# A graph attention kernel whose opening is reordered and whose loops over pairs are written out

## The diff under test

- x and adj: the first two adjacency tiles come in four transfers of 1024 columns (0.5 MB) each, in place of two halves. The order was x0, x1, adj half, x2, x3, rest; it is x0, adj q0, x1, adj q1, x2, x3, rest. GpSimd waits for each quarter by itself.
- TensorE warms up with 8 fp32 matmuls in place of 10 transposes, and does 4 more between the transposes of the first and second x quarter.
- PE, ACT and DVE have all pairs written out in place of a loop over pairs 2 to 15; GpSimd and SP keep their loops.
- The high and low parts of the third x quarter and the second xw split move from ahead of the first masked pass of tile 0 into the steps of the first pair.

```diff
--- before.py
+++ after.py
@@ -147,7 +147,7 @@
         xwT_begun = sem("xwT_begun")
         xwT_hi_ready = sem("xwT_hi_ready")
         xwT_split = sem("xwT_split")
-        adj_begun = [sem(f"adj_begun{s}") for s in range(2)]
+        adj_begun = [[sem(f"adj_begun{s}{c}") for c in range(QUARTERS - 1)] for s in range(2)]
         bias_ready = sem("bias_ready")
         passed = sem("passed")
 
@@ -250,7 +250,6 @@
 
         def over_pairs(eng, pair, peeled, drained=2):
 
-
             for j in range(peeled):
                 pair(j)
             with eng.Fori(peeled, PAIRS) as j:
@@ -258,6 +257,11 @@
             for j in range(PAIRS, PAIRS + drained):
                 pair(j)
 
+        def written_out(pair, drained=2):
+
+            for j in range(PAIRS + drained):
+                pair(j)
+
         def set_up_ps(c):
 
             return work_ps[:, 2 * (c % 2):2 * (c % 2) + 2, :].rearrange("p a b -> p (a b)")
@@ -267,7 +271,8 @@
 
             eng.sem_inc(passed, 1)
 
-        WARM_UP = 10
+        WARM_UP = 8
+        KEEP_WARM = 4
 
         HEAD = 1
         HEAD_RELU_LAG = 2
@@ -295,13 +300,20 @@
         @block.sync
         def _(sp):
             n = TILES // QUARTERS
+
+            def begin_adj(s, c):
+                cols = slice(HALF * c, HALF * c + HALF)
+                sp.dma_start(adj[:, s, cols], adj_rows[s, :, 0, cols])\
+                    .then_inc(adj_begun[s][c] if c < QUARTERS - 1 else adj_loaded[s], 16)
+
             for c in range(QUARTERS):
                 sp.dma_start(x[:, n * c:n * c + n, :], x_rows[:, n // 2 * c:n // 2 * c + n // 2, :, :]).then_inc(x_loaded[c], 16)
-                if c == 1:
-                    sp.dma_start(adj[:, 0, 0:N // 2], adj_rows[0, :, 0, 0:N // 2]).then_inc(adj_begun[0], 16)
-            sp.dma_start(adj[:, 0, N // 2:N], adj_rows[0, :, 0, N // 2:N]).then_inc(adj_loaded[0], 16)
-            sp.dma_start(adj[:, 1, 0:N // 2], adj_rows[1, :, 0, 0:N // 2]).then_inc(adj_begun[1], 16)
-            sp.dma_start(adj[:, 1, N // 2:N], adj_rows[1, :, 0, N // 2:N]).then_inc(adj_loaded[1], 16)
+                if c < 2:
+                    begin_adj(0, c)
+            for c in range(2, QUARTERS):
+                begin_adj(0, c)
+            for c in range(QUARTERS):
+                begin_adj(1, c)
 
             STORE_LAG = 5
 
@@ -352,8 +364,8 @@
 
             def make_mask(i, s, c):
                 cols = slice(HALF * c, HALF * c + HALF)
-                if first(i, 2) and c < 2:
-                    pool.wait_ge(adj_begun[s], 16)
+                if first(i, 2) and c < QUARTERS - 1:
+                    pool.wait_ge(adj_begun[s][c], 16)
                 elif c == 0 or first(i, 2):
                     pool.wait_ge(adj_loaded[s], 8 * (i - s) + 16)
                 if not first(i, 2):
@@ -446,8 +458,10 @@
 
             pe.wait_ge(ident_ready, 1)
             for k in range(WARM_UP):
-                nc.tensor.transpose(score_ps[:, 1, 0:P], ident[:, :], ident[:, :])
+                nc.tensor.matmul(score_ps[:, 1, 0:P], ident[:, :], ident[:, :], start=True, stop=True)
             make_xT(0)
+            for k in range(KEEP_WARM):
+                nc.tensor.matmul(score_ps[:, 1, 0:P], ident[:, :], ident[:, :], start=True, stop=True)
             make_xT(1)
 
             def scores(j, r):
@@ -565,7 +579,7 @@
                         nc.tensor.transpose(score_ps[:, 0, 0:P], flag_wide[:, :], ident[:, :]).then_inc(flag_turned, 1)
                     mix(j, r)
 
-            over_pairs(pe, pair, peeled=2)
+            written_out(pair)
 
             pe.wait_ge(flag_ready, 1)
             general = pe.value_load(flag_word[0:1, 0:1], min_val=0, max_val=1)
@@ -642,8 +656,6 @@
             x_high(1)
             xwT_high(0)
             xT_high(1)
-            x_high(2)
-            xwT_high(1)
 
             def do_head_relu(j, r):
 
@@ -738,12 +750,14 @@
                     if isinstance(j, int) and j == 0 and r == 9:
                         xwT_high(2)
                         xwT_high(3)
+                    if isinstance(j, int) and j == 0 and r == 2:
+                        xwT_high(1)
                     if isinstance(j, int) and j == 0 and r in (3, 5):
                         xT_high(2 + r // 4)
-                    if isinstance(j, int) and j == 0 and r == 7:
-                        x_high(3)
-
-            over_pairs(act, pair, peeled=2)
+                    if isinstance(j, int) and j == 0 and r in (5, 7):
+                        x_high(r // 2)
+
+            written_out(pair)
 
             act.wait_ge(flag_ready, 1)
             general = act.value_load(flag_word[0:1, 0:1], min_val=0, max_val=1)
@@ -816,8 +830,6 @@
             do_x_low(1)
             split_xwT(0)
             split_xT(1)
-            do_x_low(2)
-            split_xwT(1)
 
             def do_low(j, r):
                 off, g = back_t(j, r, LO_LAG)
@@ -1015,10 +1027,12 @@
                     do_masked(j, r)
                     do_max(j, r, 1)
                     do_last_leaky(j, r)
+                    if isinstance(j, int) and j == 0 and r == 3:
+                        split_xwT(1)
                     if isinstance(j, int) and j == 0 and r in (4, 6):
                         split_xT(r // 2)
-                    if isinstance(j, int) and j == 0 and r == 8:
-                        do_x_low(3)
+                    if isinstance(j, int) and j == 0 and r in (8, 10):
+                        do_x_low(r // 2 - 2)
                     if isinstance(j, int) and j == 0 and r == 11:
                         split_xwT(3)
                     if isinstance(j, int) and j == 1 and r in X_RANGE_AT:
@@ -1032,7 +1046,7 @@
                     if isinstance(j, int) and j == 0 and r == 9:
                         split_xwT(2)
 
-            over_pairs(dve, pair, peeled=2)
+            written_out(pair)
 
             dve.wait_ge(flag_ready, 1)
             general = dve.value_load(flag_word[0:1, 0:1], min_val=0, max_val=1)
```

## What the kernel has to compute

```
hw = hidden[None, :, :] * W[:, None, :]
e = einsum('knd,md->knm', hw, hidden) + b[:, None, None]
e = leaky_relu(e, negative_slope=0.2)
alpha = where(adj == 1, e[0], -9e15)      # also 2, 3, 4 for heads 1 to 3
alpha = softmax(alpha, axis=-1) @ hidden
return layernorm(x + alpha)               # x: 4096x128, adj: 4096x4096 int32
```

## The kernel as it stood

| | |
|---|---|
| time, median of 3 (lowest, highest) | 482.97 us (482.79, 483.24) |
| profiled execution: its own time | 482.95 us |
| profiled execution: span | 481.1 us |
| granted TensorE clock, mean | 0.997 |
| TensorE busy | 464.2 us, 96% |
| DVE busy | 434.5 us, 90% |
| ScalarE (ACT) busy | 438.5 us, 91% |
| GpSimd (POOL) busy | 394.5 us, 82% |
| chain that ended last | PE 86%, DVE 7%, issue 3%, POOL, ACT and DMA 1% each |
| instructions | 12945 |
| DMA | 71.51 MB |

### Profiler output for the unedited kernel

The page is one execution under the profiler, slowest core; times in us unless marked ns, Lnnn a source line. Parts: engine busy times, 40 slices in busy tenths (PEclk is TensorE's granted clock), DMA queues, the critical chain, the costliest instruction groups (busy, mean ns, idle before and its releaser), DMA issues.

```text
span 481.1 us, 12945 instructions
## 1 busy us (share of the span) xinstructions
PE 464.2 (96%) x3891; PEld 359.5 (75%) x3891; DVE 434.5 (90%) x859; ACT 438.5 (91%) x558; POOL 394.5 (82%) x327
## 2 busy tenths in 40 slices
PE   6889999999999999999999999999999999999984
PEld 5457777777777777777777777777777777777773
DVE  5989999999999999999999999999999999999984
ACT  5898999999999999999999999999999999999991
POOL 1768888988888898888889888888988888898720
PEclk9999999999999999999999999999999999999998
DMA  7954423344443334444333444333444433340000
GB/s 255 408 211 177 166 81 138 158 180 174 180 150 104 133 158 180 174 180 144 105 132 163 180 174 180 138 113 127 168 179 175 180 136 108 132 169 5 2 7 21
DMA packets 12304, 71.51 MB, mean 149 GB/s; under 512 B 1792, under 2 KB 7936, under 8 KB 7936
## 3 DMA queue, kind: packets, MB, share of 16 engines
q1 hardware_dynamic: 11616, 71.31, 39.5%
q10 hardware_dynamic: 672, 0.00, 0.1%
HBM read 69.21 MB, written 2.10 MB: 148 GB/s over the span
## 4 chain that ended last, share of the span: by engine, by line
PE 86%; DVE 7%; issue 3%; POOL 1%; ACT 1%; DMA 1%; POOLq 0%; DVEq 0%; ACTq 0%
PE work_ps L548 22%; PE work_ps L521 21%; PE work_ps L550 11%; PE score_ps L470 10%; PE score_ps L479 10%; PE score_ps L471 10%; DVE probT_lo L830 2%; DVE probs L877 2%; POOL probs L368 1%; DMA x<-in_x 1%; DVE xwT_lo L786 1%; DVE xT_lo L777 1%; DVE probs L845 1%; DVE xparts L794 0%; ACT xwT_hi L627 0%
## 5 line engine op out<-in xcount | busy, mean ns | idle before, releaser
L368 POOL TENSOR_TENSOR probs<-probs,relu 128x1024 f32<-128x1024 f32 x93 | 220.3, 2368 | 45.6 <-ACT relu L679 44.7
L548 PE MATMUL work_ps<-xparts,probT_hi 128*128 128x257 f16 x1024 | 196.0, 274 | 1.4 <-DVE y L937 0.6
L830 DVE SCALAR_TENSOR_TENSOR probT_lo<-work_ps,probT_hi 128x512 f16<-128x512 f32 x256 | 174.5, 682 | 23.8 <-ACT probT_hi L716 23.2
L550 PE MATMUL work_ps<-xparts,probT_lo 128*128 128x129 f16 x1024 | 184.0, 218 | 0.0
L716 ACT ACTIVATE probT_hi<-work_ps 128x512 f16<-128x512 f32 x256 | 152.4, 596 | 27.7 <-PE work_ps L521 11.1
L521 PEld LDWEIGHTS work_ps<-ident,probs 128*128 128x128 f32 x1024 | 126.7, 140 | 48.6 <-issue 1.6
L362 POOL TENSOR_SCALAR mask<-adj 128x1024 bf16<-128x1024 int32 x128 | 149.3, 1167 | 14.8 <-DMA adj<-in_adj 12.5
L521 PE MATMUL work_ps<-ident,probs 128*128 128x128 f32 x1024 | 153.4, 273 | 1.0 <-DVE probT_lo L830 1.0
L705 ACT ACTIVATE probs<-probs,shift 128x1024 f32<-128x1024 f32 x128 | 146.4, 1144 | 0.1
L679 ACT ACTIVATE relu<-probs,relu_bias 128x1024 f32<-128x1024 f32 x124 | 141.8, 1144 | 0.0
L877 DVE CUSTOM_DVE_ANT_0 probs<-score_ps,mask,chunk_max 128x1024 f32<-128x1024 f32 x93 | 118.6, 1275 | 8.1 <-issue 8.0
(11 more groups left out here) (67 smaller groups left out, 195.1 us busy)
## 6 DMA issues: line engine op xcount, KB each, us to landing
adj<-in_adj SPq DMA_DIRECT2D x30, 2048.0 KB, 7.3
adj<-in_adj SPq DMA_DIRECT2D x4, 1024.0 KB, 12.9
x<-in_x SPq DMA_DIRECT2D x4, 512.0 KB, 8.5
out<-normed SPq DMA_DIRECT2D x32, 64.0 KB, 1.5
w_col<-in_L_gnn_W ACTq DMA_DIRECT2D x1, 2.0 KB, 4.6
b_all<-in_L_gnn_b ACTq DMA_DIRECT2D x1, 2.0 KB, 6.6
```

What stands on the lines that cost most here:

```text
L368: nc.gpsimd.tensor_tensor(part, part, relu[:, c % 2, :], ALU.add).then_inc(leaky_ready, 1)
L548: nc.tensor.matmul(mixed_ps[:, 0:2 * D + 1], hi, xparts[:, m, 0:2 * D + 1], start=(m == 0), stop=False, skip_group_check=True)
L550: last = nc.tensor.matmul(mixed_ps[:, D:2 * D + 1], lo, xparts[:, m, D:2 * D + 1], start=False, stop=(m == TILES - 1), skip_group_check=True)
L830: nc.vector.scalar_tensor_tensor(out=probT_lo[:, g % 4, :], in0=trans_ps[:, g % 3, :], scalar=PROB_SCALE, in1=probT_hi[:, g % 4, :], op0=A ...
```

## Measured

Run time went up by 0.55%.

The changed kernel takes 485.75 us (median of 4, 485.34 to 485.80) against 482.96 us before (median of 4, 482.79 to 483.24): ratio 1.0055, 95% interval 1.0038 to 1.0073. It is 2.8 us slower. The profiled execution took 485.34 us with a span of 483.5 us, 2.4 us over the span before.

The account below looks back on a forecast made before the run. It took TensorE to bound the running kernel and DVE the head from 10 to 30 us; late x quarter +0.7, DVE gap +0.3, loops -0.4 gave +0.6 us on 482.97, so 483.6 us, range 481.2 to 485.4.

Parts of the forecast that it names:

- TensorE sets the pace from about 30 us on: Running stretch: TensorE is busy all 120.00 us from 120 to 240 us, so the other 450 us give nothing.
- DVE as the limit: Head, 10 to 30 us: DVE busy 19.97 of 20 us; its stretch's start and any gaps in it can move the end.
- no gain from an earlier first masked pass: Head tile: the first masked pass comes earlier, but gains nothing while DVE owes the same work.
- the holes in DVE's stretch: Head tile: ScalarE's own copy of x between the passes opens a DVE gap of about 0.3 us more.
- the late x quarter: Head: second x quarter lands about 1.3 us later, at 9.7 us; DVE's pass starts near 10.75 us, +0.7 us.
- the fp32 warm-up: Start: first eight transposes go from 1.97 us towards half, bringing DVE's first split forward by about 0.6 us.
- the loops: End of the kernel: leaving the loops without a jump may give back up to 0.4 us.

## Looking back

### Why the prediction was wrong

The main cause of the loss: up to about 30 us DVE is the engine that sets the pace, without idle time from 10 us on before the change, and the change opens 3.16 us of waits in it (1.16, 1.27 and 0.73 us) without taking work from it. A wait, or hole, is idle time of DVE between two passes. The kernel took 485.75 us against 482.96. With the transfers and DVE's and ScalarE's passes both put back in their old order, and all else of the change kept, it took 482.93 us. Against that kernel the adjacency quarter ahead of the second x quarter costs 0.71 us by itself, the moved passes 1.10 us, and both together 2.82 us, because the passes that were moved away were the work that covered the time until the first scores, and the late quarter makes that time longer.

**What held.** TensorE sets the pace from about 30 us on, and nothing is to be had there. Call release the moment at which TensorE starts the scores that wait for DVE's second masked pass of tile 1: 30.24 us before and 32.86 us after. From it to the end of the span it was 450.9 us before, 450.6 us after and 450.7 to 451.1 us in six variants. For the first 30 us the prediction named DVE as the limit, expected no gain from an earlier first masked pass, and named the later landing of the second x quarter and holes in DVE's work as what can cost. The direction of its sum, slower by 0.6 us, was right; the sum was not, and its range (to 485.4 us) was left above.

**The step that failed: the holes in DVE's stretch.** The prediction put them at 0.3 us; behind the pass over the second x quarter they are 1.27 + 0.73 = 2.0 us. Its sentence was that DVE owes the same work whatever the order. True, but a pass whose input isn't there can't be done, and the moved passes were the ones with their inputs there.
- The hole of 1.27 us stands ahead of the first masked pass, DVE's first pass over the scores of tile 0. This waits for ScalarE's relu, the relu for the scores, and these for x and for TensorE. With only the passes put back it was gone and the time fell from 485.75 to 483.64 us. With only the second split put back, a hole of 1.18 us stood ahead of the split, whose ScalarE pass waits for DVE's last one; it takes the pass over the third x quarter as well to fill the place. That kernel took 484.67 us.
- The hole of 0.73 us stands ahead of the third masked pass. The scores of that pass stand in TensorE's list behind the last eight transposes, which wait for the second xw split. In the changed kernel this split is done behind the first masked pass; TensorE waits 1.23 us for it. ScalarE's copy of the transposes is late by that, and behind it in ScalarE's list stand the moved copy of the third x quarter and the relu of the third masked pass. That copy is the smaller part: the scores ended at 21.20 us and the relu began at 21.38 us. With only the split put back this hole was gone. In the kernel before, with only the passes moved, it was there with the same 0.73 us. The prediction looked at DVE's and ScalarE's lists and left out TensorE's, where this wait is written.

**A second step mis-sized: the late x quarter.** Worked out from 1 MB in 2.6 us, half a megabyte was to delay it by 1.3 us, to 9.7 us, and DVE's pass over it by 0.7 us. It landed at 10.06 us, 1.7 us late, and the pass started at 11.15 us, 1.1 us late. From 6 to 8 us the DMA engines moved 147 GB/s, where they had moved 312 before; what slowed them isn't shown. That the pass is late costs less than its hole: in the kernels with the old order of transfers and the new warm-up, a pass over x ran beside a mask pass of GpSimd and took 1.98 or 1.99 us in place of 1.22, while in the changed kernel, and in that with only the passes put back, none did. So 1.46 us of hole less 0.76 us is 0.70 us, beside the 0.71 us by which that kernel was slower than with both orders put back. By the Trainium skill, page "DMA: Bandwidth & Descriptors", section "Queues, rings and completion order", a DMA engine takes the descriptors of one ring in order; the trace agrees: the adjacency quarter issued ahead is masked from 8.03 us, before x lands, and x was not there before 10.06 us in any of the four profiles with that order; with the quarter issued behind it, x was used by 8.40 us.

**A third: the fp32 warm-up.** It was to bring DVE's first split forward by 0.6 us. The first eight transposes took 1.91 us in place of 1.97, and the split started at 8.39 us in place of 8.50. In five of the six profiles with the new warm-up they took 1.68 to 1.91 us. In one, of the kernel with only the transfers put back, they took 1.11 us and the split started at 7.75 us, more than was forecast; why that moment differs from run to run isn't shown. The new warm-up did make TensorE fast soon after: with x in time, the second eight transposes took 1.09 us, where after the old warm-up of transposes they took 1.97 us in both profiles that have it. By the Trainium skill, page "TensorE: Matmul & The Clock Gate", section "Part 4: PE-mode transpose", transposes don't count as work for the clock as matmuls do; the pair of 1.97 and 1.09 us agrees. It doesn't prove it, as the new warm-up also kept TensorE busy almost without a wait from 1.56 us to 7.93 us in the changed kernel, where the old one was followed by a wait of 1.22 us.

In the changed kernel, however, x came late, TensorE was idle for 2.15 us, its granted clock was then 0.58 and 0.50 in the windows from 10 to 13.4 us, and the transposes took 1.81 us. With 11 in place of 4 matmuls in the gap they took 1.09 us, the hole ahead of the first masked pass closed and the time fell to 484.99 us. So the half clock, 1.2 GHz in place of 2.4, is a link by which the late quarter reaches the first masked pass. With the passes put back the transposes took 1.97 us too, and no hole stood there; so the half clock costs only where the passes are moved, and may make up 0.76 us of the 1.0 us that the two changes cost only together. That is argued from these two runs and not shown, and the 1.0 us itself is within the noise of the four times that it is made of; the release in the same four kernels gives 0.87 us.

**A fourth: the loops.** Up to 0.4 us was to come back where loops are left; no row of the trace before shows this term. With quarters, warm-up and written-out pairs but both old orders, the kernel took 482.93 us against 482.94: nothing, within 0.5 us. Its time from the release to the end was 450.9 us, as before. The written-out code was not timed alone, so a gain and a loss that cancel are not ruled out, but the least of these times, 450.6 us, leaves room for 0.3 us at most.

**Not foreseen, and on the good side:** one pass over x that took 1.81 us before took 1.22 us, since it no longer fell on a mask pass of GpSimd. It gives back 0.59 us, and DVE's first split started 0.11 us earlier: 3.16 - 0.59 - 0.11 = 2.46 us of the 2.62 us by which the release is later. The other 0.16 us are not assigned.

### What to carry to other kernels

Where one engine has no idle time, its passes may be reordered only by when their inputs are ready. Walk every hole back through all the engines' lists, the in-order list of TensorE too, before a pass is called free to move: what looks like a delay of the important pass may be the filling that hides its latency. And a transfer put ahead of another delays the second by at least its own bytes: half a megabyte, 1.3 us at the rate before, made it 1.7 to 2.1 us here. If the reordering is meant to serve one consumer, look first at whether that consumer waits last. Warm-up work on TensorE can be lost in a wait behind it: after waits of 1.08 and 1.26 us the transposes still took 1.09 us, after waits of 2.15 to 2.47 us they took 1.81 to 1.97 us.

### What the runs showed of the hardware

- The clock column of the profile read 1.00 in the kernel before from 8 to 13.4 us, while eight transposes took 1.97 us and matmuls of 512 columns stood 0.43 us apart, twice of what both take later (1.04 and 0.21 us). In a window of the kernel before (columns as above, the clock third from the end):

```profile
12.00:13.40 1.40, 1.40 (x5) 0.52 (x4) 1.40 (x2) 1.06 (x1) 1.29 (x2) 1.00 1.09 418
```

  In the changed kernel, where the record has a fall at about 10 us, it agrees with the durations from there on. In the first microseconds, until the record's first change, the durations are the better witness.
- The same DVE pass over x (fp32 and fp16 from SBUF to fp16, 128x1024) took 1.22 us alone and up to 1.99 us beside GpSimd's mask pass; in the run with both orders put back the two met at 9.9 us:

```profile
9.72 3.15 POOL L375 TENSOR_SCALAR mask<-adj 128x1024 bf16<-128x1024 int32 x2 [7.69 <-DMA adj<-in_adj]
...
9.93 1.98 DVE L809 SCALAR_TENSOR_TENSOR xparts<-x,xparts 128x1024 f16<-128x1024 f32 x1
```

  Two masks take 3.15 us here. In the kernel before the first three pairs took 2.23 to 2.28 us, and the fourth, which met the pass of 1.81 us, 3.21 us. The splits of xT, which read one operand from PSUM, kept their 1.21 to 1.23 us beside the masks. By the Trainium skill, page "SBUF — State Buffer", section "SBUF: two separate sides", a DVE pass with two SBUF inputs and a GpSimd pass that reads SBUF shut each other out for a whole instruction; the rows fit that, both being longer by about as much as a part of the other.
- Of 12945 instructions some 1386 went with the loops, and with both old orders the time did not change (482.93 against 482.94 us). Instruction transfers rose from 0.20 to 0.72 MB and cost nothing that can be seen there.
